# A ring of row quarters, rounding in place and turns of low halfword columns in an eight-core recurrent + ternary-FFN kernel

## The chip, the cores and the metric

The program runs on all 8 cores of one Trainium2 chip. Each core has five engines: TensorE (PE, matmuls; PEld is its weight load), VectorE (DVE), ScalarE (ACT), GpSimd (POOL) and SyncE (SP, which here only issues DMAs). The metric is the device time in microseconds of the slowest core.

## The reference, cut to what matters

```python
xn = _layernorm(x)                                   # x [4, 2048, 2048]
# attention part: selective recurrence
ssm = xn @ Wx ; gate = sigmoid(xn @ Wg + bg)
delta = softplus(delta_bias[..., :, None] + B_ssm[..., None, :])
h = exp(delta * A) * h + delta * delta               # scan over 2048 steps
y_full = (einsum(h, C) spread over heads + xn * Dp) * gate
s = y_full @ Wo
# FFN part, ternary weights, 8-bit activations, inner size 8192
def activation_quant(x):
    scale = 127.0 / clip(max(abs(x)), 1e-5)
    return clip(round(x * scale), -128, 127) / scale
def bit_linear(x, w, b):                             # x / rms(x), quantized; sign(w) * mean|w|
    return einsum(activation_quant(rmsnorm(x)), sign(w) * mean(abs(w))) + b
g = silu(bit_linear(gelu(bit_linear(xn, w1, b1)), w2, b2))
out = x + s * g
```

## The kernel before

A core owns 1024 tokens (eight tiles of 128) of one of four sequences and reads the 1024 ahead of them for the recurrence. Nothing is scheduled by a tool: each engine runs a list written by hand, and the engines meet in counting semaphores. The order on an engine is the order of its code, so an instruction that waits holds up all behind it.

The stages: (1) layer norm and quantization of the own tiles, k1 turned into k1T, and the first FFN product in groups of 16 matmuls against the signs of w1, with results stored to S1sc; (2) the recurrence, on VectorE and ScalarE, beside the rest of these groups; (3) sixteen gates of 128 columns each (`gate`, 32 matmuls each), whose product with the spread y makes yfB; (4) the projection by Wo, 32 groups u of 32 matmuls (`wo_group`), evicted by ScalarE into `sev` (`wo_evict`) and stored to ssc; (5) the rows: for each token tile t, four quarters c of the 8192 inner columns are loaded (`row<-S1sc`), scaled with the bias added (`z_step`, VectorE), Gelu (ScalarE), sum of squares (`square`, ScalarE) and largest value (`largest`, VectorE), then `row_factors` (short VectorE operations with one power on GpSimd between), rounding (`rounding`), turned on TensorE by transposes against the identity (`turn_rows(t, j)`, two PSUM banks of eight) and evicted to k2T[t] (`evict_k2`); (6) the second FFN product, `group2(q, t)`, 64 pieces q of w2 times 8 tiles t, four matmuls each, 512 groups; a piece needs its sign (ScalarE) and its sum of absolute values (VectorE); (7) the last elementwise steps.

Rows and projection are interwoven: tiles 0 and 1 are turned among the gates (TURN_MID, TURN_END), tiles 2 to 5 among projection groups (`wo_ahead(t)`, `wo_between`), tile 7 among product groups of q = 0 and 1. ROW_DVE and ROW_ACT say how many row steps each engine has done after each gate.

Rounding works by adding MAGIC, 1.5 x 2^23, to the f32 value, so that the sum has no fraction. A second VectorE operation subtracts MAGIC into a bf16 piece `k2c`, which TensorE turns (L949, read by L1166). For tiles 4 to 7 ScalarE does the adding for two of four quarters (L692). The four row quarters lie in one place each, so a quarter of the next tile is loaded only when that of this tile is rounded. k2T[5] and k2T[6] lie where yfB lies, so tile 5's evictions wait for the whole projection.

## Time and profile before

| | us |
|---|---|
| median of 3 runs | 1472.86 (1472.44 to 1517.82) |
| profiled execution, its own time | 1469.62 |
| its span on the slowest core (core 7) | 1467.9 |
| spans of the eight cores | 1457.7 to 1467.9 |
| TensorE, VectorE, ScalarE busy | 1292.2, 948.3, 859.0 |

The span runs from the first to the last instruction of the core. Busy times are those of one core; they overlap, and an engine that is idle costs only where the end waits for it. All cores do the same work.

### The profile page before, as it was taken

To read this page: it belongs to the slowest core of one execution; us is meant where nothing else is said; L and a number is where in the kernel's file an instruction comes from. 1 tells how busy PE (TensorE), PEld (TensorE's weight loads), DVE (VectorE), ACT (ScalarE), POOL (GpSimd) and SP (SyncE) were. 2 spreads that over 40 slices of the span, in tenths; PEclk is the share of its full clock that TensorE was granted. 3 is DMA by queue.
4 is the path that set the end of the run, shared out by engine and by line. 5 is a ranking of instruction groups with operands and counts; after the bars stand their busy time and mean duration, and the time that the engine had idled before them with its cause. 6 is when DMAs were issued, how large, how long until landed. Compare 5 with 4: busy or idle time off the path is not lost.

```text
span 1467.9 us, 20281 instructions; the slowest of 8 cores (1457.7 to 1467.9 us)
## 1 busy us (share of the span) xinstructions
PE 1292.2 (88%) x6980; PEld 636.4 (43%) x6980; DVE 948.3 (65%) x886; ACT 859.0 (59%) x796; POOL 61.8 (4%) x102
## 2 busy tenths in 40 slices
PE   2789898899999999999899997614999999999997
PEld 1344444444333333334345886512444444444443
DVE  6861345326999999984889864687554444442454
ACT  4643577626888988864776757788444334332111
POOL 1110001000000000000000000000001001000000
PEclk9999999999999999999999999756999999999999
DMA  9977999934455445359766586633977667654996
GB/s 295 338 227 185 331 317 326 316 121 154 152 172 171 148 154 173 113 153 251 155 129 176 180 223 159 201 146 108 321 271 257 241 217 230 237 200 157 264 296 222
DMA packets 81780, 311.55 MB, mean 212 GB/s; under 512 B 9616, under 2 KB 17808, under 8 KB 55312
## 3 DMA queue, kind: packets, MB, share of 16 engines
q1 hardware_dynamic: 51760, 230.71, 47.8%
q0 software_dynamic: 8320, 41.69, 12.5%
q10 hardware_dynamic: 21600, 37.87, 6.9%
q8 instruction: 57, 0.93, 0.3%
q14 instruction: 43, 0.35, 0.1%
HBM read 269.60 MB, written 58.72 MB: 224 GB/s over the span
## 4 chain that ended last, share of the span: by engine, by line
PE 53%; DMA 12%; issue 12%; ACT 10%; DVE 10%; ACTq 1%; POOL 0%; DVEq 0%; SPq 0%; POOLq 0%
PE pm L1223 30%; PE pm L1057 10%; DMA w1f<-w1blk 6%; PE pm L1142 5%; DVE d L856 3%; PE pm L1105 2%; PE pm L1208 2%; DMA S1sc<-ev 2%; ACT absj L496 2%; PE pm L1166 2%; DVE sl L746 2%; DMA row<-S1sc 2%; DVE d L874 1%; DMA ssc<-sev 1%; ACT a L598 1%
## 5 line engine op out<-in xcount | busy, mean ns | idle before, releaser
L1057 PE MATMUL pm<-sl,k1T 128*128 128x512 bf16 x2048 | 466.8, 384 | 22.0 <-ACT k1T L548 22.0
L1223 PE MATMUL pm<-sg,k2T 128*128 128x512 fp8e4 x2048 | 444.9, 380 | 2.2 <-DMA sg<-sgsc 2.2
L1057 PEld LDWEIGHTS pm<-sl,k1T 128*128 128x128 bf16 x2048 | 195.8, 99 | 283.5 <-issue 68.3
L1223 PEld LDWEIGHTS pm<-sg,k2T 128*128 128x128 bf16 x2048 | 200.6, 98 | 244.4 <-issue 5.8
L988 DVE TENSOR_REDUCE aw<-w2f 128x1 f32<-128x2048 f32 x64 | 145.8, 2285 | 128.0 <-DMA w2f<-w2blk 127.8
L718 ACT ACTIVATE sg<-w2f 128x2048 fp8e4<-128x2048 f32 x46 | 87.9, 1910 | 165.0 <-PE pm L1223 154.7
L1142 PE MATMUL pm<-xnT_ow,WgB 128*128 128x512 bf16 x512 | 115.5, 383 | 3.3 <-DVE yfB L971 3.3
L1208 PE MATMUL pm<-WoB,yfB 128*128 128x256 bf16 x1024 | 114.4, 274 | 3.2 <-DVE yfB L971 3.1
L1166 PE MATMUL pm<-eyeb_t,k2c 128*128 128x128 bf16 x512 | 41.7, 242 | 77.7 <-DVE k2c L949 68.4
L1208 PEld LDWEIGHTS pm<-WoB,yfB 128*128 128x128 bf16 x1024 | 100.1, 98 | 15.5 <-issue 3.7
L496 ACT ACTIVATE absj<-w1f 128x2048 int8<-128x2048 f32 x48 | 91.1, 1898 | 11.9 <-DMA w1f<-w1blk 5.5
L651 ACT ACTIVATE k2T<-pm 128x1024 bf16<-128x1024 bf16 x64 | 61.9, 1022 | 41.2 <-PE pm L1166 41.2
L908 DVE SCALAR_TENSOR_TENSOR row<-row,a1col,b1B_t 128x2048 f32<-128x2048 f32 x32 | 74.6, 2348 | 16.5 <-DMA row<-S1sc 16.0
L754 DVE TENSOR_SCALAR ev<-pm 128x512 f32<-128x512 f32 x64 | 43.8, 685 | 62.0 <-PE pm L1057 52.2
L746 DVE TENSOR_SCALAR sl<-w1f 128x2048 bf16<-128x2048 f32 x48 | 58.1, 1210 | 32.9 <-DMA w1f<-w1blk 30.0
L598 ACT ACTIVATE a<-d,At_t 128x1024 f32<-128x1024 f32 x64 | 73.5, 1149 | 9.5 <-ACT d L594 0.4
L856 DVE TENSOR_TENSOR d<-eB,pm 128x1024 f32<-128x1024 f32 x64 | 77.5, 1210 | 2.4 <-PE pm L1117 2.3
L594 ACT ACTIVATE d<-d 128x1024 f32<-128x1024 f32 x64 | 67.1, 1049 | 18.1 <-ACT ev L515 14.1
L1142 PEld LDWEIGHTS pm<-xnT_ow,WgB 128*128 128x128 bf16 x512 | 49.3, 99 | 63.4 <-issue 8.6
L864 DVE TENSOR_TENSOR_SCAN d<-a,d,d 128x1024 f32<-128x1024 f32 x32 | 75.1, 2347 | 1.4 <-ACT d L600 1.1
L864 DVE TENSOR_TENSOR_SCAN d<-a,d 128x1024 f32<-128x1024 f32 x32 | 73.1, 2286 | 1.5 <-ACT d L600 1.2
L732 ACT ACTIVATE zb<-zb 128x512 f32<-128x512 f32 x32 | 20.1, 630 | 91.8 <-DVE zb L1031 91.8
(112 smaller groups left out, 1205.1 us busy)
## 6 DMA issues: line engine op xcount, KB each, us to landing
w1f<-w1blk SPq DMA_DIRECT2D x80, 1024.0 KB, 8.7
w2f<-w2blk SPq DMA_DIRECT2D x64, 1024.0 KB, 6.7
S1sc<-ev ACTq DMA_DIRECT2D x128, 256.0 KB, 3.6
row<-S1sc SPq DMA_DIRECT2D x32, 1024.0 KB, 7.4
xt<-x_sh POOLq DMA_DIRECT2D x8, 1024.0 KB, 10.5
WgB<-Wg POOLq DMA_DIRECT2D x16, 512.0 KB, 6.5
WoB<-Wo POOLq DMA_DIRECT2D x8, 1024.0 KB, 13.1
ssc<-sev SPq DMA_DIRECT2D x32, 256.0 KB, 2.5
```

The costliest lines, as they stand in the source:

```text
L496: e.activation(out=absj[:], in_=w1f[i % 3][:], func=AF.Abs, accum_out=aw1[:, q:q + 1]).then_inc(abs1, 1)
L598: e.activation(out=a[:], in_=d[:], func=AF.Exp, scale=At[:, h:h + 1]).then_inc(ex_done, 1)
L718: e.activation(out=sg2[q % 4][:], in_=w2f[i % 3][:], func=AF.Sign, saturate=False).then_inc(sgn2, 1)
L746: e.tensor_scalar(out=sl_of(ib)[:, (q % 4) * 2048:(q % 4 + 1) * 2048], in0=w1f[i % 3][:], scalar1=TINY, scalar2=-TINY, op0=ALU.min, op1=AL ...
L856: e.tensor_mul(d_t[r % 6][:], eB[:, half * TOWN:(half + 1) * TOWN], pm[:, 2048:3072]).then_inc(dm_done, 1)
L864: e.tensor_tensor_scan(out=d[:], data0=a_t[r % 3][:], data1=d[:], initial=d_t[(r - 1) % 6][:, TOWN - 1:TOWN] if r % 2 else 0.0, op0=ALU.mu ...
L908: e.scalar_tensor_tensor(out=rc, in0=rc, scalar=a1col[:, t:t + 1], in1=b1B[:, c * 2048:(c + 1) * 2048], op0=ALU.mult, op1=ALU.add).then_in ...
L988: e.reduce_sum(out=aw1[:, 64 + q:65 + q], in_=w2f[i % 3][:], axis=AX.X, apply_absolute_value=True).then_inc(abs2, 1)
L1057: m = e.matmul(bank(n % 4), k1T[:, k * TOWN + t * 128:k * TOWN + (t + 1) * 128], sl_of(ib)[:, k * 512:(k + 1) * 512], start=(k == 0), stop ...
L1142: m = e.matmul(gate_banks(c)[:, tc * 512:(tc + 1) * 512], WgB[wg_place(c)][:, k * 128:(k + 1) * 128], xnT_ow[:, k * TOWN + tc * 512:k * TO ...
L1208: m = e.matmul(wo_bank(u)[:, h * 256:(h + 1) * 256], yfB[:, k * TOWN + t * 128:k * TOWN + (t + 1) * 128], wo_place(p)[:, k * 256:(k + 1) * ...
L1223: m = e.matmul(bank2(t), k2T[t][:, ic * 128:(ic + 1) * 128], sg2[q % 4][:, c * 512:(c + 1) * 512], start=(ic == 0), stop=(ic == 63))
```

## The change

Rounding: MAGIC is raised by LOW = 16384, so that the low 16 bits of each rounded word are 16384 plus the integer. VectorE rounds all four quarters in place and subtracts nothing. The transposes read these low halves as bf16 with a step of two elements; they pass the bits through, and the evictions read PSUM as int16, add -16384 and write bf16. k1 is handled alike, with two buffers vq and no k1b. Of each tile's eight turned banks VectorE evicts the last two, ScalarE the first six.

Rows: five quarters form a ring (`row_piece`), so the first quarter of the next tile is loaded ahead; a quarter's place is free when the one of five before is turned. Squares of one quarter follow its Gelu at once, and z steps and maxima alternate.

Gate: sigmoid(v) is taken as (1 + tanh(v/2)) / 2; yfB is (tanh + 1) * sf, and the projection's evictions scale by 0.5.

Projection: 3, 4, 4 and 14 groups stand ahead of tiles 2, 3, 4 and 5 (before: 5, 7, 7, 7), with half groups behind the single turns of tiles 2 to 4, and group 31 behind the first turn of tile 5. Stores of `sev` go from SyncE's queue to ScalarE's, with two buffers for three.

w2: four pieces are loaded early into one place, one after the other, and 24 product groups (q = 0 to 3, tiles 0 to 5) stand among the turns of tiles 5, 6 and 7.

```diff
-MAGIC = 12582912.0
+LOW = 16384.0
+MAGIC = 12582912.0 + LOW
...
-    ROW_DVE = [0, 1, 2, 4, 7, 10] + [2 * c for c in range(6, 16)]
...
-
...
-    TURN_END = {7: (0, 1), 8: (0, 3), 13: (1, 0), 14: (1, 2)}
+    ROW_DVE = [0, 1, 5, 7, 10, 13, 16, 17, 20, 22, 25, 28, 31, 32, 35, 37]
...
+
...
+    TURN_END = {6: (0, 0), 7: (0, 2), 12: (1, 0), 13: (1, 2)}
+
+    def wo_between(t):
+
+        return {2: (3, 4), 3: (9, 10), 4: (15, 16)}[t]
 
     def wo_ahead(t):
 
-        return {2: range(0, 5), 3: range(7, 14), 4: range(16, 23), 5: range(25, 32)}.get(t, range(0))
-
-    def wo_between(t, j):
-
-        return {(2, 0): 5, (2, 2): 6, (3, 0): 14, (3, 2): 15, (4, 0): 23, (4, 2): 24}.get((t, j))
-
-
...
+        return {2: range(0, 3), 3: range(5, 9), 4: range(11, 15), 5: range(17, 31)}[t]
+
+    WO_EVICT = {35: (0,), 36: (1,), 38: (2,), 40: (3,), 43: (4,), 45: (5,), 47: (6,), 49: (7,), 50: (8,), 52: (9,), 56: (10,),
...
+    SIGN_AT = {78: 0, 89: 1, 98: 2, 103: 3}
+    ABS_AT = {93: 0, 97: 1, 108: 2, 112: 3}
...
-        vq = sb("vq", 190 * KB, D, F32)
-        k1b = [sb(f"k1b{i}", (198 + 4 * i) * KB, D, BF16) for i in range(2)]
+        vq = [sb(f"vq{i}", (190 + 8 * i) * KB, D, F32) for i in range(2)]
+        vq_low = [v.bitcast(BF16) for v in vq]
...
-        row = sb("row", 102 * KB, INNER, F32)
-        k2c = [sb(f"k2c{i}", (134 + 2 * i) * KB, 1024, BF16) for i in range(4)]
-        sqd = sb("sqd", 134 * KB, 2048, BF16)
-        sev = [sb("sev0", 140 * KB, 512, F32), sb("sev1", 2 * KB, 512, F32), sb("sev2", 4 * KB, 512, F32)]
+        row = sb("row", 102 * KB, 5 * 2048, F32)
+        row_low = row.bitcast(BF16)
+        sqj = [sb(f"sqj{t}", at * KB, 2048, I8) for t, at in enumerate((38, 54, 203, 86, 142, 134, 2, 2))]
...
+        def low_halves(words, k):
+
+            return words[:, k * 256:(k + 1) * 256:2]
+
+        def row_piece(t, c):
+            at = (4 * t + c) % 5
+            return row[:, at * 2048:(at + 1) * 2048]
+        def w2_place(i):
+
+            return w2f[2] if i < 4 else w2f[(i - 4) % 3]
...
+            def row_load(n):
+                if n == 4:
+                    e.wait_ge(py_done, 32)
+                elif n >= 5:
+                    e.wait_ge(tp_done, 2 * (n - 5) + 2)
+                if n == 24:
+                    e.wait_ge(sq2_done, 24)
+                t, c = n // 4, n % 4
+                e.dma_start(out=row_piece(t, c), in_=S1_hbm[t][:, c * 2048:(c + 1) * 2048]).then_inc(row_in[n % 5], 16)
+
+            def w2_load(i):
+                if i == 0:
+                    e.wait_ge(wo_done, 28)
+                elif w2_before(i) is None:
+                    e.wait_ge(z_done, 32)
+                else:
+                    e.wait_ge(sgn2, SIGNS2[w2_before(i)])
+                    e.wait_ge(abs2, w2_before(i) + 1)
+                    if KEPT2[w2_before(i)]:
+                        e.wait_ge(sgk_set, KEPT2[w2_before(i)])
+                e.dma_start(out=w2_place(i)[:], in_=w2_hbm[ORDER2[i]]).then_inc(w2_in[i % 3], 16)
+
+            for n in range(25):
+                if n in (2, 3):
+                    b1_load(n)
+                row_load(n)
+            w2_load(0)
+            for n in range(25, 29):
+                row_load(n)
+            w2_load(1)
+            w2_load(2)
+            for n in range(29, 32):
+                row_load(n)
+            w2_load(3)
+
             def b2_load(db):
...
-                t, i = j // 16, j % 16
-                if i < 4:
-                    gelu(t, i)
-                elif i < 8:
-                    square(t, i - 4)
+                if j == 0:
+                    return gelu(0, 0)
+                t, i = (j - 1) // 14, (j - 1) % 14
+                if i == 7:
+                    if t < 7:
+                        gelu(t + 1, 0)
+                elif i >= 8:
+                    evict_k2(t, i - 8)
+                elif i % 2:
+                    gelu(t, (i + 1) // 2)
                 else:
-                    evict_k2(t, i - 8)
+                    square(t, i // 2)
 
             for c in range(16):
                 e.wait_ge(pg_done, c + 1)
-                e.activation(out=gate_banks(c), in_=gate_banks(c), func=AF.Sigmoid, bias=bgc[:, c:c + 1]).then_inc(gt_done, 1)
+                if c == 0:
+                    e.wait_ge(dve_set, 2)
+                e.activation(out=gate_banks(c), in_=gate_banks(c), func=AF.Tanh, scale=0.5,
+                             bias=bgh[:, c:c + 1]).then_inc(gt_done, 1)
...
-                e.tensor_scalar(out=vq[:], in0=vq[:], scalar1=c_(18), scalar2=MAGIC, op0=ALU.mult,
-                                op1=ALU.add).then_inc(st, 1)
-                ns += 5
-                e.wait_ge(st, ns)
-                if L >= 2:
-                    e.wait_ge(trk_done, 2 * (L - 1))
-                e.tensor_scalar(out=k1b[L % 2][:], in0=vq[:], scalar1=MAGIC, scalar2=None,
-                                op0=ALU.subtract).then_inc(k1_done, 1)
+                ns += 4
+                e.tensor_scalar(out=vq[L % 2][:], in0=vq[L % 2][:], scalar1=c_(18), scalar2=MAGIC, op0=ALU.mult,
...
             def rounding(t, c):
-                rc = row[:, c * 2048:(c + 1) * 2048]
-                if t >= 4 and c % 2:
-                    e.wait_ge(q1a_done, 2 * (t - 4) + c // 2 + 1)
-                else:
-                    e.tensor_scalar(out=rc, in0=rc, scalar1=hs[:, 13:14], scalar2=MAGIC, op0=ALU.mult,
-                                    op1=ALU.add).then_inc(q1_done, 1)
-                    e.wait_ge(q1_done, 4 * t + c + 1 if t < 4 else 16 + 2 * (t - 4) + c // 2 + 1)
-                for p in range(2):
-                    n = 8 * t + 2 * c + p
-                    if n >= 16:
-                        e.wait_ge(tp_done, n - 2)
-                    elif n >= 4:
-                        e.wait_ge(tp_done, n - 3)
-                    e.tensor_scalar(out=k2c_place(n)[:], in0=row[:, (2 * c + p) * 1024:(2 * c + p + 1) * 1024],
-                                    scalar1=MAGIC, scalar2=None, op0=ALU.subtract).then_inc(q2_done, 1)
+                e.wait_ge(sq2_done, 4 * t + 4)
+                e.tensor_scalar(out=row_piece(t, c), in0=row_piece(t, c), scalar1=hs[:, 13:14], scalar2=MAGIC, op0=ALU.mult,
+                                op1=ALU.add).then_inc(q2_done, 1)
+
+            def evict_k2(t, p):
+                n = 8 * t + p
+                if t == 4:
+                    e.wait_ge(wo_done, 8)
+                if t == 5:
+                    e.wait_ge(wo_done, 32)
+                e.wait_ge(tp_done, n + 1)
+                e.tensor_scalar(out=k2T[t][:, p * 1024:(p + 1) * 1024], in0=bank_int(4 + n % 2), scalar1=-LOW, scalar2=None,
+                                op0=ALU.add).then_inc(tev_d, 1)
+
+            def abs_sum2(i):
+                e.wait_ge(*w2_ready(i))
+                e.reduce_sum(out=aw1[:, 64 + ORDER2[i]:65 + ORDER2[i]], in_=w2_place(i)[:], axis=AX.X,
+                             apply_absolute_value=True).then_inc(abs2, 1)
 
             def row_step(j):
-                t, i = j // 13, j % 13
-                if i < 4:
-                    z_step(t, i)
-                elif i < 8:
-                    largest(t, i - 4)
-                elif i == 8:
+                if j == 0:
+                    return z_step(0, 0)
+                t, i = (j - 1) // 15, (j - 1) % 15
+                if i in (1, 2):
+                    if t >= 1:
+                        evict_k2(t - 1, 5 + i)
+                elif i in (3, 4, 6):
+                    z_step(t, (1, 2, 0, 3)[i - 3])
+                elif i in (0, 5, 7, 8):
+                    largest(t, (0, 1, 2, 3)[(0, 5, 7, 8).index(i)])
+                elif i == 9:
+                    if t < 7:
+                        z_step(t + 1, 0)
+                elif i == 10:
                     row_factors(t)
                 else:
...
-            for t in range(2, 8):
+            for t in range(2, 5):
                 for u in wo_ahead(t):
                     wo_group(u)
                 for j in range(4):
                     turn_rows(t, j)
-                    if t == 7:
-
-                        if j % 2 == 0:
-                            e.wait_ge(sgn2, j // 2 + 1)
-                        for t2 in range(3 * (j % 2), 3 * (j % 2) + 3):
-                            group2(j // 2, t2)
-                    if wo_between(t, j) is not None:
-                        wo_group(wo_between(t, j))
-            for q in range(2):
+                    wo_half(wo_between(t)[j // 2], j % 2)
+            for u in wo_ahead(5):
+                wo_group(u)
+            turn_rows(5, 0)
+            wo_group(31)
+            turn_rows(5, 1)
+            e.wait_ge(sgn2, 1)
+            group2(0, 0)
+            group2(0, 1)
+            turn_rows(5, 2)
+            group2(0, 2)
+            group2(0, 3)
+            turn_rows(5, 3)
+            group2(0, 4)
+            group2(0, 5)
+            e.wait_ge(sgn2, 2)
+            for t in range(3):
+                group2(1, t)
+            for j in range(4):
+                turn_rows(6, j)
+                if j < 3:
+                    group2(1, 3 + j)
+            e.wait_ge(sgn2, 3)
+            for t in range(6):
+                group2(2, t)
+            for j in range(4):
+                turn_rows(7, j)
+                if j == 0:
+                    e.wait_ge(sgn2, 4)
+                if j < 3:
+                    group2(3, 2 * j)
+                    group2(3, 2 * j + 1)
+            for q in range(4):
                 for t in (6, 7):
                     group2(q, t)```

TensorE, at the turns of row tiles 4 (its last) and 5. `row` and `k2c` are what is turned, k2T_1xx the turned tile, sg a sign piece. Before:

```order
326 L1166 MATMUL pm<-eyeb_t,k2c_119 128x128 x8
327 L1208 MATMUL pm<-WoB_128,yfB 128x256 x32
328 L1166 MATMUL pm<-eyeb_t,k2c_120 128x128 x8
329 L1166 MATMUL pm<-eyeb_t,k2c_118 128x128 x8
330 L1208 MATMUL pm<-WoB_128,yfB 128x256 x96
331 L1208 MATMUL pm<-WoB_129,yfB 128x256 x128
332 L1166 MATMUL pm<-eyeb_t,k2c_119 128x128 x8
333 L1166 MATMUL pm<-eyeb_t,k2c_120 128x128 x8
```

After:

```order
310 L1210 MATMUL pm<-eyeb_t,row 128x128 x16
311 L1250 MATMUL pm<-WoB_129,yfB 128x256 x112
312 L1250 MATMUL pm<-WoB_130,yfB 128x256 x128
313 L1250 MATMUL pm<-WoB_129,yfB 128x256 x128
314 L1250 MATMUL pm<-WoB_130,yfB 128x256 x96
315 L1210 MATMUL pm<-eyeb_t,row 128x128 x16
316 L1250 MATMUL pm<-WoB_130,yfB 128x256 x32
317 L1210 MATMUL pm<-eyeb_t,row 128x128 x16
318 L1271 MATMUL pm<-sg_0_142,k2T_131 128x512 x4
319 L1271 MATMUL pm<-sg_0_142,k2T_132 128x512 x4
320 L1210 MATMUL pm<-eyeb_t,row 128x128 x16
```

Ahead of tile 5 stood 7 groups (224 matmuls), now 14 and the last half group of tile 4 (464); the rest of the projection is one group behind the first turn, and product groups follow.

VectorE, one steady tile. Before, from one tile's z steps to its first subtractions:

```order
568 L908 SCALAR_TENSOR_TENSOR row<-row,a1col,b1B_t 128x2048 x4
569 L913 TENSOR_REDUCE hs<-row 128x1 x4
570 L919 TENSOR_REDUCE hs<-hs 128x1
571 L921 TENSOR_REDUCE hs<-hs 128x1
572 L923 TENSOR_SCALAR hs<-hs 128x1
573 L926 TENSOR_SCALAR a1col<-hs 128x1
574 L929 RECIPROCAL hs<-a1col 128x1
575 L931 TENSOR_SCALAR hs<-hs 128x1
576 L940 TENSOR_SCALAR row<-row,hs 128x2048
577 L949 TENSOR_SCALAR k2c_119<-row 128x1024
578 L949 TENSOR_SCALAR k2c_120<-row 128x1024
```

After, from the rounding of tile 3 to that of tile 4, the factor chain left out:

```order
515 L970 TENSOR_SCALAR row<-row,hs 128x2048 x4
516 L946 TENSOR_REDUCE hs<-row 128x1
517 L980 TENSOR_SCALAR k2T_134<-pm 128x1024 x2
518 L941 SCALAR_TENSOR_TENSOR row<-row,a1col,b1B_t 128x2048 x2
519 L946 TENSOR_REDUCE hs<-row 128x1
520 L941 SCALAR_TENSOR_TENSOR row<-row,a1col,b1B_t 128x2048
521 L946 TENSOR_REDUCE hs<-row 128x1 x2
522 L941 SCALAR_TENSOR_TENSOR row<-row,a1col,b1B_t 128x2048
```

The subtractions are gone; two evictions of the tile before stand behind the first maximum and ahead of the z steps.

ScalarE, behind the last projection evictions (`sev`), where tile 5's turned banks wait. After:

```order
655 L671 ACTIVATE sev_126<-pm 128x512
656 L663 DMA ssc<-sev_125 128x2x256
657 L663 DMA ssc<-sev_126 128x2x256
658 L737 ACTIVATE sg_0_142<-w2f_141 128x2048
659 L703 ACTIVATE k2T_136<-pm 128x1024 x6
```

The sign of w2 piece 0 now stands ahead of tile 5's evictions; before, L651's evictions (k2T_135 there) followed the sev evictions directly.

## Rows read from the trace of the kernel before

**Rows 1.** The page, part 1: busy us, share of the span, instructions.

```profile
PE 1292.2 (88%) x6980; PEld 636.4 (43%) x6980; DVE 948.3 (65%) x886; ACT 859.0 (59%) x796; POOL 61.8 (4%) x102
```

**Rows 2.** Stretches: length, busy PE, PEld, DVE, ACT, POOL; clock, DMA share, GB/s.

```profile
60.00:140.00 80.00, 71.06 (x369) 33.66 (x367) 40.52 (x62) 33.94 (x30) 6.85 (x7) 0.96 0.80 238
140.00:285.00 145.00, 126.85 (x744) 63.95 (x743) 62.84 (x103) 98.74 (x99) 8.28 (x14) 0.95 0.95 314
...
795.00:943.00 148.00, 126.12 (x1216) 111.85 (x1216) 101.93 (x91) 102.58 (x106) 4.69 (x8) 0.96 0.67 182
943.00:1024.00 81.00, 27.98 (x229) 19.84 (x230) 62.90 (x59) 67.76 (x56) 1.08 (x2) 0.59 0.42 149
1024.00:1461.00 437.00, 434.74 (x2017) 196.82 (x2014) 209.45 (x167) 146.07 (x108) 17.28 (x32) 1.00 0.74 244
```

**Rows 3.** Waits of TensorE, 657 to 1025 us: total, times, longest.

```profile
PE pm L1166 <- DVE k2c L949: 68.4, 7, 24.0
```

**Rows 4.** VectorE in order of time, tiles 2, 5, 6, 7: start, us.

```profile
812.17 1.29 DVE L940 TENSOR_SCALAR row<-row,hs 128x2048 f32<-128x2048 f32 x1
...
941.11 1.29 DVE L940 TENSOR_SCALAR row<-row,hs 128x2048 f32<-128x2048 f32 x1
...
976.07 1.29 DVE L940 TENSOR_SCALAR row<-row,hs 128x2048 f32<-128x2048 f32 x1
...
1005.36 0.16 DVE L921 TENSOR_REDUCE hs<-hs 128x1 f32<-128x4 f32 x1 [1.25 <-ACT sqd L641]
...
1007.54 1.29 DVE L940 TENSOR_SCALAR row<-row,hs 128x2048 f32<-128x2048 f32 x1
```

**Rows 5.** TensorE in order of time: first projection groups, turns, the product.

```profile
795.31 17.63 PE L1208 MATMUL pm<-WoB,yfB 128*128 128x256 bf16 x160 [3.11 <-DVE yfB L971]
...
943.52 1.86 PE L1166 MATMUL pm<-eyeb_t,k2c 128*128 128x128 bf16 x16 [8.96 <-DVE k2c L949]
...
1023.07 1.06 PE L1166 MATMUL pm<-eyeb_t,k2c 128*128 128x128 bf16 x16
...
1433.04 27.85 PE L1223 MATMUL pm<-sg,k2T 128*128 128x512 fp8e4 x128 [2.15 <-DMA sg<-sgsc]
```

**Rows 6.** Groups of VectorE, 0 to 300 us: a subtraction, a bf16 copy from PSUM.

```profile
L814 DVE TENSOR_SCALAR k1b<-vq 128x2048 bf16<-128x2048 f32 x8 | 9.8, 1227 | 1.3 <-DVE vq L808 1.1
...
L761 DVE COPY xnT_ow<-pm 128x1024 bf16<-128x1024 bf16 x8 | 5.5, 692 | 16.4 <-PE pm L1067 16.4
```

**Rows 7.** Groups by form, 660 to 1050 us: busy, mean ns, idle before.

```profile
L908 DVE SCALAR_TENSOR_TENSOR row<-row,a1col,b1B_t 128x2048 f32<-128x2048 f32 x32 | 74.6, 2348 | 16.5 <-DMA row<-S1sc 16.0
L913 DVE TENSOR_REDUCE hs<-row 128x1 f32<-128x2048 f32 x32 | 71.4, 2278 | 2.3 <-ACT row L630 2.3
L651 ACT ACTIVATE k2T<-pm 128x1024 bf16<-128x1024 bf16 x64 | 61.9, 1022 | 41.2 <-PE pm L1166 41.2
...
L949 DVE TENSOR_SCALAR k2c<-row 128x1024 bf16<-128x1024 f32 x64 | 42.2, 692 | 17.9 <-PE pm L1166 13.6 <-DVE row L940 4.0
...
L940 DVE TENSOR_SCALAR row<-row,hs 128x2048 f32<-128x2048 f32 x24 | 30.8, 1283 | 0.7
...
L664 ACT ACT_TABLE_LOAD x7 | 9.0, 1283 | 7.7 <-PE pm L1142 7.6
L630 ACT ACT_TABLE_LOAD x7 | 9.0, 1283 | 11.7 <-DVE row L908 11.7
...
L680 ACT ACTIVATE sg<-w2f 128x2048 fp8e4<-128x2048 f32 x2 | 3.7, 1894 | 0.0
```

**Rows 8.** DMA issues, KB, us to landing: at 852 to 861, 903 to 907, 926 to 943.

```profile
row<-S1sc SPq DMA_DIRECT2D x4, 1024.0 KB, 8.4
...
row<-S1sc SPq DMA_DIRECT2D x2, 1024.0 KB, 16.5
...
ssc<-sev SPq DMA_DIRECT2D x2, 256.0 KB, 17.3
...
ssc<-sev SPq DMA_DIRECT2D x7, 256.0 KB, 2.5
```

287 lines of the change are left out of this document (135 added, 152 removed).

## The prediction

> **What bounds the kernel now.** I read the busy shares first: TensorE works 88% of the span and no other engine passes 65% [rows 1]. Then the stretches, to see where the missing 12% lie. From 1024 us on TensorE is busy 434.7 of 437 us; from 795 to 943 it is busy 126.1 of 148; from 943 to 1024 only 28.0 of 81, at a granted clock of 0.59, which is little above the lower level (1.2 GHz) of the two [rows 2]. That last stretch is the hole. The waits say what is missing there: 68.4 us in 7 waits for VectorE's k2c, the rounded row pieces, the longest 24.0 us [rows 3]. So the end is set like this: once row tile 7 is turned, TensorE runs the rest of the second FFN product without a gap. Whatever brings the last turn forward counts in full, and so does every product group done before it. The start times of a tile's first rounding (812.2, 941.1, 976.1, 1007.5) show the pace of the row tiles, 31 to 35 us at the end [rows 4]; VectorE with its chain sets it.
>
> I call R(t) the start of tile t's first rounding, T5 the first turn of tile 5 (before: 943.5 [rows 5]) and take the stages in order.
>
> **Front part, 0 to 657.** VectorE loses one 1.23 us pass and its 0.18 us wait for each of eight row tiles [rows 6], 1.4 x 8 = 11 us. In the first three tiles TensorE follows VectorE; later it has four product groups per tile and is the longer one (71.1 of 80 us busy), and behind it DMA is 0.95 busy from 140 to 285 [rows 2]. So only some 3 x 1.4 = 4 us can be handed on, and the full DMA may take it back. Bounds 0 and 11; I take 3 us, near the lower end, because the DMA row is the nearest to what follows. The tiny halving of bgc is one 128x16 operation, nothing. VectorE is filled in the recurrence, which is unchanged.
>
> **The gates, 657 to 795.** Tanh stands in the set of Gelu if the seven table loads ahead of the gate and the seven ahead of Gelu go; each is 1.28 us, 18 us of ScalarE together [rows 7]. ScalarE is not what TensorE waits for here. The steps are also dealt out anew (ROW_DVE, ROW_ACT). A gate costs TensorE 7.3 us and VectorE 2.5, which leaves room for two row operations of 2.3. Walking the slots, tile 0 can be turned some 5 us earlier, tile 1's first turn waits about 3 us behind gate 12, and projection group 0 still waits for the last gate product. I keep 795.3 [rows 5] as the start of the projection; 4 us either way.
>
> **VectorE's bill for a row tile.** Before: four z steps (2.35), four maxima (2.28), roundings (1.28) and eight 0.69 us subtractions. The subtractions go, 42.2 us in all. All four roundings are now VectorE's (eight more, 10.3 us), and two of eight turned banks are evicted there. An int16 read from PSUM is not in this trace; the nearest rows are its bf16 copy of the same shape, 0.69 us [rows 6], and at the other end one that gets no speed-up from 16 bits, double that, 1.4 us. I take 0.69: +11 us for sixteen. Net 21 us less. The new steady period is 4 x 2.35 + 4 x 2.28 + 4 x 1.28 + 2 x 0.69 + 2.2 (the factor chain, from L921 to L940 [rows 4]) = 27.2 us, and a new wait: VectorE must evict banks 6 and 7 of the tile before it may go on, and these come last from TensorE. The four turns lie between half groups of the projection: 1.3 + 4 x 1.06 + 3 x 1.77 = 10.9 us after R, while VectorE is free at 5.1 + 2.3 = 7.4. That is 3.5 us of wait, so 30.7 us a tile. The ring lends only one quarter ahead: quarters 1 to 3 are still loaded after the turn of the same quarter of the tile before. They have 10 us; landing took 8.4 us where the queue held rows alone and 16.5 next to a WoB load [rows 8].
>
> **Tiles 2 to 4 and T5.** After 795.3 VectorE has three z, three maxima and the factors left: 16.1 us, R(2) = 811.4, then R(3) = 842.1, R(4) = 872.8. TensorE: a projection group is 17.63 / 5 = 3.53 us [rows 5]. Three groups to 805.9, wait until 811.4 + 1.3 = 812.7; tile 2 (four turns, four half groups) 11.3, four groups 14.1, wait until 843.4; the same again, 874.1, to 885.4. Now the fourteen groups ahead of tile 5: 49.4 us, T5 = 934.8. Rows are ready by R(5), near 910, so TensorE is the late one. T5 comes 8.7 us earlier than before.
>
> **T5 to the last turn.** Turn 0 and group 31 end at 939.4. ScalarE then has its last projection eviction (0.6), the new w2 sign (1.9 by [rows 7], L680) and two evictions of about 1 us each (L651) before turn 1 has a free bank: turn 1 ends near 945, and with two product groups (1.7) and a turn (1.1), twice, tile 5 is turned at 950.6. In the code of before no sign stood ahead of these evictions. VectorE: two evictions, then two w2 sums of 2.28, four z, three maxima and the factors, 24.4 us, R(6) = 975. Before it was 976.1: the gain is eaten, since the z steps wait behind the evictions and the two sums are new in this chain (before, all w2 sums came after the rows). For tile 6 TensorE is at the lower clock after its wait, as in [rows 5] (a turn 1.86): 1.3 + 4 x 1.9 + 3 x 1.7 = 14.0, evictions 1.4, then 2 sums, 3 z, 3 maxima, factors, 20.7: R(7) = 1011.2, against 1007.5. The last turn ends 1.3 + 1.9 + 3.4 + 3 x 1.06 + 4 x 0.87 = 13.3 us later, 1024.5, and the groups of tiles 6 and 7 wait 1.5 us more for VectorE's last evictions, since no group stands behind the last turn any more: 1026.
>
> **The rest.** Before, 12 product groups of 512 stood ahead of the last turn's end (1024.1), and 500 took 436.8 us to 1460.9, 0.874 each [rows 5]. Now 24 stand ahead, in time when TensorE idled: 488 x 0.874 = 426.5. The w2 pieces for q = 4 can be loaded once z is done (1002) and land before 1026, so no gap there. End of TensorE 1452.5, the tail of 7.0 us as before: 1459.5, less the 3 of the front: 1456.5, against 1467.9. That is **11.4 us less**. The profiled execution took 1469.6, with 1.7 us around its span; the median of the runs is 1472.86. So 1472.9 - 11.4 = **1461 us**, 0.8% less. A measurement of this kernel tells apart about 2%, so this counts as no change.
>
> **A rule against it.** The turns read the low halves of the f32 words, every second bf16, as stationary operand; every turn in this trace reads packed columns, and 16 take 1.06 us [rows 5]. The Trainium skill, page "TensorE: Matmul & The Clock Gate", section "Weight-path perf modes — Fast Weight Load (FWL) and DoubleRow", says that weights are read 32 bits at a time, two bf16 for one, and also that the pattern may be packed or strided. Its page "SBUF — State Buffer", section "Door 1: The DMA port swizzle", has consecutive accesses to one 16-byte line at full speed; four of these columns lie in such a line, so by it the stride is free. No run here shows either yet. By the second the sum stays as it is, by the first the slower rival below comes about.
>
> **Rivals.**
> - *VectorE's relief passes in full.* For it: VectorE's k2c is the wait. Then 21 us less of VectorE, 10.4 us of earlier groups and 3 of the front all count: 34 us, **1438**. Against it: the fourteen groups make TensorE the late one at T5, and the chain behind was recounted above. 0.17.
> - *Strided turns are slow (slower than before).* If a turn costs double, +1.06 us, TensorE loses 8 x 1.06 in the gates, 12 x 1.06 in tiles 2 to 4 (there VectorE waits for them as well, so the waits don't absorb it), and 4 x 1.06 in each of tiles 5 to 7: 8.5 + 12.7 + 12.7 = 34 us, **1495**. It decides from 11.4 / 32 = 0.36 us a turn: above 1.4 us each the kernel is slower than before. Nothing in the trace shows a strided read, so 0.12.
> - *The burst of projection evictions jams.* Groups 21 to 31 are evicted in one go, with two buffers, each waiting for the store two before it; at 2.5 us a store [rows 8] a pair is paced at 3.1 us, just under TensorE's 3.53. But a store took 17.3 us next to row and WoB loads [rows 8]. One such landing adds 15 us to T5: **1476**. The stores are now in ScalarE's queue, ahead of nothing, and few rows load then: 0.13.
> - *My walk*, 1461: 0.58; by itself 1450 to 1472 (gates 4, front 3, evictions at 1.4 us 4, WoB landings 2 to 3).
>
> **Range and chances.** 1440 to 1483 holds the walk, the jam and the nearer half of the two outer cases. Faster by over 2% (below 1443.4): the first rival, 0.16. Slower by over 2% (above 1502.3): only strided turns dearer than double, 0.03. Within 2%: 0.81.
>
> **What would show it.** A turn of 16 still 1.06 us at the higher clock; no table load between gate and Gelu; T5 near 935 (less 3); tile starts 30 to 31 us apart for 2 to 4, near 972 and 1008 for 6 and 7; the last turn near 1021; TensorE without gaps after it. I am wrong if int16 evictions or strided turns are dear, if fourteen groups are not back to back, or if the front part gives more than 3 us.

## The result, and the profile after

The changed kernel took **1505.03 us** (median of 4 runs, 1502.09 to 1511.07) beside 1476.14 for the kernel before on the same chip: a ratio of **1.021, 95% interval 1.0158 to 1.0261**. Forecast were 1461 us and a range of 1440 to 1483. It is slower, by some 2%, and outside the range. The profiled execution had a span of 1500.5 us on core 0, 32.6 more than before. In what follows kernels are compared by their ratio to the kernel before, run on the same chip; runs in which one die was disturbed are left out of the ratios, though they move some medians, so spans of the profiled execution stand beside the ratios.

The engines' work shrank as the diff promises. The page of the changed kernel, busy us, share, instructions:

```profile
PE 1305.1 (87%) x6980; PEld 642.2 (43%) x6980; DVE 915.2 (61%) x839; ACT 813.2 (54%) x759; POOL 62.6 (4%) x101
```

Against [rows 1] VectorE does 33 us less and ScalarE 46 us less. So the loss is in waiting. The stretches of the changed kernel, columns as in [rows 2], cut at its own first projection group, first turn of tile 5 and last turn:

```profile
60.00:140.00 80.00, 67.97 (x354) 32.28 (x353) 33.27 (x55) 33.57 (x29) 6.85 (x7) 0.94 0.76 226
140.00:285.00 145.00, 127.90 (x738) 63.74 (x736) 62.42 (x103) 96.07 (x98) 9.54 (x14) 0.95 0.95 312
801.00:971.00 170.00, 131.17 (x1181) 114.26 (x1182) 96.69 (x77) 87.66 (x89) 5.01 (x9) 0.87 0.57 156
971.00:1068.00 97.00, 45.61 (x326) 27.73 (x323) 55.25 (x44) 56.95 (x51) 1.09 (x2) 0.72 0.46 160
1068.00:1490.00 422.00, 418.50 (x1939) 189.58 (x1940) 202.12 (x162) 139.99 (x103) 17.35 (x32) 1.00 0.74 241
```

The product behind the last turn is as dense as before (418.5 of 422 us). The two stretches ahead of it have grown: 170 us for 148, and 97 for 81, although the second holds 12 product groups more. The rest of the loss is the start of the projection, 801.1 for 795.3 [rows 5]. TensorE in order of time shows where, and answers to [rows 5]:

```profile
801.14 12.13 PE L1250 MATMUL pm<-WoB,yfB 128*128 128x256 bf16 x96 [3.55 <-DVE yfB L1015]
...
834.70 1.92 PE L1210 MATMUL pm<-eyeb_t,row 128*128 128x128 bf16 x16 [7.03 <-ACT k2T L703]
...
905.16 1.86 PE L1210 MATMUL pm<-eyeb_t,row 128*128 128x128 bf16 x16 [14.96 <-DVE row L970]
...
920.74 50.82 PE L1250 MATMUL pm<-WoB,yfB 128*128 128x256 bf16 x464
971.40 1.06 PE L1210 MATMUL pm<-eyeb_t,row 128*128 128x128 bf16 x16
972.29 3.66 PE L1250 MATMUL pm<-WoB,yfB 128*128 128x256 bf16 x32
990.09 1.92 PE L1210 MATMUL pm<-eyeb_t,row 128*128 128x128 bf16 x16 [14.14 <-ACT k2T L703]
...
1066.48 1.06 PE L1210 MATMUL pm<-eyeb_t,row 128*128 128x128 bf16 x16
```

Two new waits of TensorE are for ScalarE's bank evictions, k2T L703: 7.03 us ahead of tile 2's fourth turn, 14.14 ahead of tile 5's second. T5 comes at 971.4 (before 943.5) and the last turn ends at 1067.5 (before 1024.1), 43.4 us later; the 12 groups done ahead of it give 12 x 0.874 = 10.5 us back, which leaves 32.9, about the difference of the spans (32.6).

VectorE in order of time, for [rows 4], with its own evictions (L980) of tiles 2, 3 and 5:

```profile
816.50 4.88 DVE L970 TENSOR_SCALAR row<-row,hs 128x2048 f32<-128x2048 f32 x4 [0.17 <-DVE hs L964]
835.82 0.69 DVE L980 TENSOR_SCALAR k2T<-pm 128x1024 bf16<-128x1024 int16 x1 [12.25 <-PE pm L1210]
...
859.02 4.87 DVE L970 TENSOR_SCALAR row<-row,hs 128x2048 f32<-128x2048 f32 x4 [0.17 <-DVE hs L964]
874.15 1.29 DVE L980 TENSOR_SCALAR k2T<-pm 128x1024 bf16<-128x1024 int16 x2 [8.05 <-PE pm L1210]
903.62 4.87 DVE L970 TENSOR_SCALAR row<-row,hs 128x2048 f32<-128x2048 f32 x4 [0.18 <-DVE hs L964]
...
998.64 1.29 DVE L980 TENSOR_SCALAR k2T<-pm 128x1024 bf16<-128x1024 int16 x2 [38.90 <-PE pm L1210]
```

The tiles start 42.5 and 44.6 us apart, where 30.7 were forecast: VectorE waits 12.25 and 8.05 us for banks that TensorE turns late. In tile 2 TensorE turns late because of ScalarE. ScalarE from 814 to 836 us:

```profile
814.50 0.38 ACTq L663 DMA_DIRECT2D ssc<-sev  x1
816.16 0.58 ACT L671 ACTIVATE sev<-pm 128x512 f32<-128x512 f32 x1
819.15 1.94 ACT L703 ACTIVATE k2T<-pm 128x1024 bf16<-128x1024 int16 x2 [2.41 <-PE pm L1210]
820.22 0.37 ACTq L663 DMA_DIRECT2D ssc<-sev  x1
820.98 0.60 ACT L671 ACTIVATE sev<-pm 128x512 f32<-128x512 f32 x1
822.93 1.94 ACT L703 ACTIVATE k2T<-pm 128x1024 bf16<-128x1024 int16 x2 [1.35 <-PE pm L1210]
832.99 0.60 ACT L671 ACTIVATE sev<-pm 128x512 f32<-128x512 f32 x1 [8.12 <-DMA ssc<-sev]
833.06 0.37 ACTq L663 DMA_DIRECT2D ssc<-sev  x1
833.53 1.94 ACT L703 ACTIVATE k2T<-pm 128x1024 bf16<-128x1024 int16 x2
```

This is how a landing gets into the chain. The pieces are counted from 0; the buffer of piece 1 is also that of piece 3. The store of piece 1 is issued only at 820.22, behind the wait of the next piece's eviction; the eviction of piece 3 needs that very buffer and stands 8.12 us until the store has landed; behind it in ScalarE's order stands the eviction of the banks (833.53), for which the fourth turn waits (834.70), for which VectorE waits (835.82), and its z steps wait behind that.

Tiles 3 and 4 lose their time in two other places. There the eviction ahead of the banks waits not for a landing but for a half group that TensorE does only behind its turn (5.00 us in tile 3, 4.89 in tile 4), and the landings stand ahead of ScalarE's row steps, so that VectorE waits for a Gelu:

```profile
868.61 0.60 ACT L671 ACTIVATE sev<-pm 128x512 f32<-128x512 f32 x1 [5.00 <-PE pm L1250]
...
883.95 0.60 ACT L671 ACTIVATE sev<-pm 128x512 f32<-128x512 f32 x1 [4.86 <-DMA ssc<-sev]
```

```profile
886.51 2.29 DVE L946 TENSOR_REDUCE hs<-row 128x1 f32<-128x2048 f32 x1 [6.55 <-ACT row L679]
```

In the order of the code a ring of two with the store one piece late is a ring of one: each eviction waits for the landing of a store issued behind the eviction just before it. The sum of ScalarE's waits for stores between 657 and 1080 us, first of the kernel before, then of the changed one (in all, times, longest):

```profile
ACT sev L625 <- DMA ssc<-sev: 19.8, 5, 9.4
```

```profile
ACT sev L671 <- DMA ssc<-sev: 55.9, 16, 8.1
```

A landing of these stores took 2.1, 2.4 and 12.7 us in the changed kernel (least, median, most), and 2.1, 2.5 and 17.4 before: these stores are no slower, they are waited for more often.

### The profile page after: what moved, and what is told of

Same layout as the page of the kernel before. It is cut to its first block, busy times and chain, and to the rows that moved or that the text cites. A ratio compares the mean times of both kernels' runs of the same rounds, so it can differ in the third digit from the quotient of the medians.

```text
span 1500.5 us, 20096 instructions; the slowest of 8 cores (1483.8 to 1500.5 us)
## 1 busy us (share of the span) xinstructions
PE 1305.1 (87%) x6980; PEld 642.2 (43%) x6980; DVE 915.2 (61%) x839; ACT 813.2 (54%) x759; POOL 62.6 (4%) x101
## 4 chain that ended last, share of the span: by engine, by line
PE 51%; DMA 15%; DVE 13%; issue 12%; ACT 8%; ACTq 1%; POOL 0%; DVEq 0%; SPq 0%; POOLq 0%
PE pm L1271 29%; PE pm L1100 10%; DMA w1f<-w1blk 6%; DMA ssc<-sev 5%; PE pm L1185 4%; DVE d L887 3%; PE pm L1148 2%; DVE row L941 2%; DMA S1sc<-ev 2%; PE pm L1210 2%; DVE sl L782 2%; ACT absj L534 2%; DVE d L905 1%; DMA WgB<-Wg 1%; ACT row L679 1%
## 5 line engine op out<-in xcount | busy, mean ns | idle before, releaser
L1271 PE MATMUL pm<-sg,k2T 128*128 128x512 fp8e4 x2048 | 450.3, 382 | 18.7 <-ACT sg L737 14.5
L1271 PEld LDWEIGHTS pm<-sg,k2T 128*128 128x128 bf16 x2048 | 201.0, 99 | 262.2 <-issue 26.7
L757 ACT ACTIVATE sg<-w2f 128x2048 fp8e4<-128x2048 f32 x44 | 84.0, 1910 | 160.7 <-PE pm L1271 146.9
L1250 PE MATMUL pm<-WoB,yfB 128*128 128x256 bf16 x1024 | 121.9, 283 | 3.6 <-DVE yfB L1015 3.6
L1185 PE MATMUL pm<-xnT_ow,WgB 128*128 128x512 bf16 x512 | 116.2, 385 | 0.3 <-DMA WgB<-Wg 0.3
L1210 PE MATMUL pm<-eyeb_t,row 128*128 128x128 bf16 x512 | 42.3, 246 | 81.9 <-DVE row L970 55.9
L1250 PEld LDWEIGHTS pm<-WoB,yfB 128*128 128x128 bf16 x1024 | 103.4, 102 | 18.8 <-issue 3.8
L679 ACT ACTIVATE row<-row 128x2048 f32<-128x2048 f32 x32 | 61.0, 1906 | 46.3 <-DVE row L941 46.3
L946 DVE TENSOR_REDUCE hs<-row 128x1 f32<-128x2048 f32 x32 | 72.7, 2280 | 20.6 <-ACT row L679 20.6
L941 DVE SCALAR_TENSOR_TENSOR row<-row,a1col,b1B_t 128x2048 f32<-128x2048 f32 x32 | 74.6, 2343 | 7.0 <-DMA row<-S1sc 6.9
L895 DVE TENSOR_TENSOR_SCAN d<-a,d,d 128x1024 f32<-128x1024 f32 x32 | 75.1, 2348 | 1.9 <-ACT d L639 1.1
L1210 PEld LDWEIGHTS pm<-eyeb_t,row 128*128 128x128 bf16 x512 | 37.5, 112 | 90.6 <-issue 87.7
L1185 PEld LDWEIGHTS pm<-xnT_ow,WgB 128*128 128x128 bf16 x512 | 49.5, 99 | 61.0 <-issue 6.6
## 6 DMA issues: line engine op xcount, KB each, us to landing
w1f<-w1blk SPq DMA_DIRECT2D x80, 1024.0 KB, 8.9
w2f<-w2blk SPq DMA_DIRECT2D x64, 1024.0 KB, 6.6
S1sc<-ev ACTq DMA_DIRECT2D x128, 256.0 KB, 3.6
row<-S1sc SPq DMA_DIRECT2D x32, 1024.0 KB, 6.8
xt<-x_sh POOLq DMA_DIRECT2D x8, 1024.0 KB, 10.2
WoB<-Wo POOLq DMA_DIRECT2D x8, 1024.0 KB, 11.0
ssc<-sev ACTq DMA_DIRECT2D x32, 256.0 KB, 2.4
```

What stands on the lines that cost most here:

```text
L679: e.activation(out=row_piece(t, c), in_=row_piece(t, c), func=AF.Gelu).then_inc(ge_done, 1)
L757: e.activation(out=sg2[q % 4][:], in_=w2_place(i)[:], func=AF.Sign, saturate=False).then_inc(sgn2, 1)
L941: e.scalar_tensor_tensor(out=row_piece(t, c), in0=row_piece(t, c), scalar=a1col[:, t:t + 1], in1=b1B[:, c * 2048:(c + 1) * 2048], op0=ALU. ...
L1185: m = e.matmul(gate_banks(c)[:, tc * 512:(tc + 1) * 512], WgB[wg_place(c)][:, k * 128:(k + 1) * 128], xnT_ow[:, k * TOWN + tc * 512:k * TO ...
L1210: m = e.transpose(bank_bf(4 + n % 2)[:, k * 128:(k + 1) * 128], low_halves(row_low[:, at:at + 4096], 8 * (n % 2) + k), eyeb[:])
L1250: m = e.matmul(wo_bank(u)[:, h * 256:(h + 1) * 256], yfB[:, k * TOWN + t * 128:k * TOWN + (t + 1) * 128], wo_place(p)[:, k * 256:(k + 1) * ...
```

## The experiments

Three theories stood at the outset. A: the landings of the stores hold ScalarE. B: TensorE is late with fourteen groups ahead of tile 5, by itself. C: VectorE's two bank evictions stretch its period.

**1. Store behind its own eviction.**

```
-                if u >= 1:
-                    wo_store(u - 1)
-                if u == 31:
-                    wo_store(31)
+                wo_store(u)
```

> The changed kernel with one difference: the store of a projection piece is issued right behind its own eviction, not behind the next one, so an eviction waits for a store that had a whole eviction more to land. Theory A (the two-deep ring of sev with late stores holds ScalarE, 55.9 us of waits for ssc, and with it the bank evictions): waits for ssc fall from 55.9 to under 30 us, the 13 evictions ahead of tile 5's turn 1 end 8 us earlier, tile 2's fourth turn 3 us earlier; time 1505 - 15 = 1490. Theory B (TensorE is simply late with the fourteen groups ahead of tile 5, and VectorE's period sets tiles 2 to 4): same waits or fewer, time within 3 us of 1505. Theory C (VectorE's two bank evictions in its chain are what lengthens the period): no change either, 1505.

Measured: ratio **1.0105** (1.0063 to 1.0147), span 1493.6. The waits for ssc fell to

```profile
ACT sev L671 <- DMA ssc<-sev: 19.1, 8, 6.6
```

A's first half holds, 11 to 15 us. In the trace it comes from the burst alone: from T5 to turn 1 pass 8.8 us for 18.7, while tiles 2 to 4 still start 42.5 and 43.9 us apart.

**2. No projection eviction among the bank evictions of tiles 2 to 4; 3. both.**

```
-    WO_EVICT = {35: (0,), 36: (1,), 38: (2,), 40: (3,), 43: (4,), ... 50: (8,), 52: (9,), 56: (10,), ...
+    WO_EVICT = {35: (0,), 36: (1,), 42: (2, 3), 43: (4,), ... 56: (8, 9), 57: (10,), ... 70: (15, 16), ...
```

> The changed kernel with one difference: no projection eviction stands between the bank evictions of tiles 2, 3 and 4 in ScalarE's order; those of the two groups between the turns come after the tile's last bank. Theory A (in the order of ScalarE a projection eviction that waits for a landing, or for a half group that TensorE does only behind the turn, holds the bank evictions): VectorE's wait for its banks in tiles 2 to 4 (L980, about 12 us each) falls to under 6, starts of tile roundings 2 to 4 stand 34 to 37 us apart instead of 42.5 and 44.9; time 1505 - 15 = 1490. Theories B and C: within 3 us of 1505.

> Both differences of the two kernels before this one: stores behind their own eviction, and no projection eviction among the bank evictions of tiles 2 to 4. Theory A: the two causes lie in different stretches (turns of tiles 2 to 4; the burst ahead of tile 5) and add up to 22 to 25 us: 1480 to 1483. Theories B and C: 1505.

Measured: **1.0211** (1.0155 to 1.0266), span 1508.9, for the order alone, and **1.012** (1.0078 to 1.0162), span 1491.7, for both: nothing on top of experiment 1. VectorE's wait for its banks did fall to 5 us a tile (5.34, 4.80, 5.04), yet its tiles still started 42 and 47 us apart, since the landings came back as waits in the row steps: in the second kernel ScalarE waited 60.1 us for ssc. My expectation of 15 us for the order was wrong, and so was that of 22 to 25 us for both; with landings in place a wait only changes the place where it shows.

**4. Six groups ahead of tiles 3 and 4, ten ahead of tile 5** (`wo_ahead`, `wo_between`, WO_EVICT to match), on top of 3.

> The kernel with both differences, and the projection groups dealt out anew: six ahead of tiles 3 and 4 each instead of four, ten ahead of tile 5 instead of fourteen. Theory A with tiles 3 and 4 paced by VectorE: the four groups (14 us) fall into time in which TensorE waits, tile 5's first turn comes 10 to 14 us earlier, 1480 - 10 = 1470. Theory B expects the same 14 us, and all of it: 1491. If the pace of tiles 2 to 4 is TensorE's after all, nothing changes against the kernel without it.

Measured: **1.0085** (1.0048 to 1.0121), span 1495.0. Some 5 us at best, and the intervals of 3 and 4 overlap almost wholly. Both theories had wanted more, A 10 to 14 us and B 14. That the median, 1491.84, is B's 1491 is luck: B started from 1505, and experiment 3 stood at 1496.6 already.

**5. Four bf16 buffers in the same 4 KB, stores late as in the changed kernel.** The sums are kept in bf16.

```
-        sev = [sb(f"sev{i}", (2 + 2 * i) * KB, 512, F32) for i in range(2)]
+        sev = [sb(f"sev{i}", (2 + i) * KB, 512, BF16) for i in range(4)]
...
```

> The changed kernel with sev as four buffers of bf16 in the 4 KB in which two of f32 stood (its sums are kept in bf16, so each store and each later load of them carries half the bytes, and the semaphores of the first product's stores serve them); orders and late stores as in the changed kernel, whose eviction now waits for a store three evictions back. Theory A (landings of the stores are what holds ScalarE, whose bank evictions and row steps stand behind): waits for ssc fall from 55.9 us to under 5, tile 2's fourth turn comes 7 us earlier, bank evictions of tile 5 10 us earlier, and the ScalarE row steps of tiles 3 to 5 lose 4 to 6 us each, which the store-order experiments could not free; time 1505 - 25 = 1480 (1475 to 1485). Theory B (TensorE's fourteen groups ahead of tile 5 are late by themselves): tile 5's first turn is bound by the stream of 464 matmuls, so only what tiles 2 to 4 gain counts: 1490 to 1494, no better than the store behind its own eviction, 1494. Theory C (VectorE's evictions): 1494 as well.

Measured: **0.9979** (0.9958 to 1.0), span 1476.1: 2.3% under the changed kernel, 34 us by the ratios; the spans of the two profiled executions differ by 24 us, and their means over the eight cores by 26.5, about the 25 that A had asked for. ScalarE's waits for ssc have shrunk to a single one of 3.4 us, and those for a projection group are what is left:

```profile
ACT sev L670 <- PE pm L1250: 36.1, 13, 5.1
```

**6. The same with six, six and ten groups**, and with the order of experiment 2.

> The kernel with four bf16 buffers, and the projection groups dealt six, six and ten ahead of tiles 3, 4 and 5 (in place of four, four, fourteen), the evictions between the turns behind the tile's banks: the redistribution that gained only 3 to 5 us while stores held ScalarE. Theory A: with the landings gone tiles 3 and 4 are paced by VectorE (31 to 35 us), the four groups fill TensorE's waits there and tile 5 starts as its rows are ready: another 10 us off, about 1470, level with or under the kernel before (its ratio 0.99 to 1.00). Theory B: 1480, 14 us under the kernel with fourteen. Theory C: VectorE's two evictions stretch the period to 40 us whatever the stores do: no better than 1488.

Measured: **0.9929** (0.9901 to 0.9957), span 1461.8. C falls as the cause of the loss: VectorE's evictions are there unchanged. What the six, six and ten groups bring by themselves is read against experiment 11, which has the order alone.

**7. The kernel before with two buffers and late stores.** Three things change together, as in the change itself: two buffers for three, ScalarE issues the stores instead of SyncE, and each is issued one piece late.

> The kernel before with one part of the change alone: sev has two buffers instead of three, and ScalarE issues the store of a piece behind the next piece's eviction, where SyncE issued it. Theory A: waits for ssc rise from 19.8 us to 45 or more, and the kernel before gets slower by 10 to 20 us: ratio 1.007 to 1.014. Theories B and C: within 3 us, ratio 0.998 to 1.002.

Measured: **1.0137** (1.01 to 1.0174), span 1490.5, with

```profile
ACT sev L624 <- DMA ssc<-sev: 44.7, 11, 11.2
```

The handling of the stores, put alone into the other kernel, costs 20 us there. With experiment 5 this settles A. What the move from SyncE's queue to ScalarE's does by itself was not run.

**8. Two bf16 buffers: half the bytes, the same depth.**

> The changed kernel with its sums kept in bf16, but still two buffers: each store carries half the bytes, and an eviction still waits for its predecessor's landing. It parts the two things that the four bf16 buffers changed together. If the depth of the ring was the matter: a store's landing is mostly fixed time (2.3 us at least) and queueing beside row and WoB loads, so waits for ssc stay above 40 us and the time at 1495 to 1503, within 10 us of the changed kernel. If the bytes were the matter: waits under 15 us, 1475 to 1480.

Measured: **1.0132** (1.0085 to 1.0179), span 1496.0, waits for ssc

```profile
ACT sev L671 <- DMA ssc<-sev: 51.5, 13, 9.5
```

So of the 2.3% of experiment 5 some 0.8 go with the bytes and 1.5 with the depth, by the middles of the intervals; the interval of this kernel overlaps that of the changed one, so the part of the bytes is not clear of noise. Nor is 1496.0 a clean span: in this execution cores 2 and 3 had a granted clock of 0.81 from 914 to 975 us, where the changed kernel's core 0 had 1.00 from 920 to 971, and the 464 matmuls took 61.1 us for 50.8:

```profile
914.13 61.09 PE L1250 MATMUL pm<-WoB,yfB 128*128 128x256 bf16 x464
```

On the other six cores the stretch from the first projection group to the end of the last turn takes 256.2 us (mean), for 264.5 in the changed kernel and 241.0 in experiment 5: 8.3 us with the bytes, 15.2 with the depth, the same shares.

**9. The kernel before with four bf16 buffers** (stores with SyncE).

> The kernel before with four bf16 buffers for the sums in place of three of f32; its stores stay with SyncE. It shows what the rest of the change (in-place rounding, tanh gate, ring of five, early w2 pieces, the moved groups) is worth once neither side waits for stores. Before, ScalarE waited 19.8 us for ssc, in 5 waits. Theory A, with the mechanism of the forecast: some 3 to 8 us less than before, 1467 to 1472 (ratio 0.995 to 0.998), so that the change proper, at 1474 with fourteen groups and 1464 with ten, is worth -5 to +7 us. If stores never bound the kernel before: 0.998 to 1.002.

Measured: **0.9927** (0.9897 to 0.9956), span 1463.3. More than expected: the four bf16 buffers are worth 0.7% even there. ScalarE's waits for ssc fall only from 19.8 to 13.0 us, and the later loads of the sums are halved too, so not all of it need be waits for stores. The fair comparison of the rest of the change is this kernel beside experiment 5: 0.9979 to 0.9927. **Without any trouble with stores, the change as it stands is still not faster than what it replaces**; with ten groups and the other order (experiment 6) it is level.

**10. First sign behind tile 5's first two bank evictions, first w2 sum ahead of VectorE's evictions of tile 5**, on top of 6 (SIGN_AT 78 to 80, ABS_AT 93 to 91).

> The kernel with four bf16 buffers and six, six, ten groups, and two steps of the early w2 pieces moved: the first sign behind tile 5's first two bank evictions instead of ahead of them, the first sum (2.28 us) ahead of VectorE's evictions of tile 5, where VectorE waits 17.6 us, instead of behind them in the chain to tile 6. By the forecast's own account of the stretch from tile 5 to the last turn (sign 1.9 us ahead of turn 1, two sums in the chain) 4 us come off: 1460. If that chain is not what sets the last turn: within 1.5 us of 1464.

Measured: **0.9923** (0.9895 to 0.9952), span 1458.7. The intervals of 6 and 10 overlap almost wholly. The stretch from the first projection group to the last turn is 3.6 us shorter in the mean of the eight cores, but their ranges overlap as well; the 4 us are not shown.

**11. Experiment 5 with the order of experiment 2.**

> The kernel with four bf16 buffers and fourteen groups ahead of tile 5, with one difference: no projection eviction between the bank evictions of tiles 2 to 4 (in the two-buffer kernel that order alone had changed nothing, since the landings came back as waits of the row steps). In the four-buffer kernel VectorE still waits 9.3 and 8.0 us in tiles 3 and 4 for its banks, because ScalarE's evictions there wait for half groups that TensorE does behind the turn. Theory A with the order as a second, smaller cause: some 4 us in each of tiles 3 and 4, tile 5's first turn 8 us earlier: 1474 - 8 = 1466. If the order only moves ScalarE's work to another place of the same chain: 1472 to 1476.

Measured: **0.9953** (0.9933 to 0.9972), span 1460.6. The intervals of 5 and 11 still overlap, but the traces agree with it: tiles 2 to 4 start 35.3 and 33.4 us apart (33.1 and 40.3 in 5), T5 is at 944.05 (951.80), and the stretch from the first projection group to the last turn is 7.0 us shorter in the mean of the eight cores, with no overlap of their ranges. Experiment 6, which differs from this one only in where the groups stand, is another 0.24% lower, and its interval overlaps this one. VectorE and TensorE of this kernel in order of time:

```profile
812.28 4.87 DVE L970 TENSOR_SCALAR row<-row,hs 128x2048 f32<-128x2048 f32 x4 [0.18 <-DVE hs L964]
...
847.60 4.87 DVE L970 TENSOR_SCALAR row<-row,hs 128x2048 f32<-128x2048 f32 x4 [0.18 <-DVE hs L964]
...
881.04 4.87 DVE L970 TENSOR_SCALAR row<-row,hs 128x2048 f32<-128x2048 f32 x4 [0.18 <-DVE hs L964]
```

```profile
893.40 50.82 PE L1250 MATMUL pm<-WoB,yfB 128*128 128x256 bf16 x464
944.05 1.06 PE L1210 MATMUL pm<-eyeb_t,row 128*128 128x128 bf16 x16
...
952.91 1.93 PE L1210 MATMUL pm<-eyeb_t,row 128*128 128x128 bf16 x16 [4.30 <-ACT k2T L703]
...
1029.52 1.06 PE L1210 MATMUL pm<-eyeb_t,row 128*128 128x128 bf16 x16
```

**12. The kernel before with four bf16 buffers and the tanh gate alone.**

```
-  e.activation(out=gate_banks(c), in_=gate_banks(c), func=AF.Sigmoid, bias=bgc[:, c:c + 1]) ...
+  e.activation(out=gate_banks(c), in_=gate_banks(c), func=AF.Tanh, scale=0.5, bias=bgh[:, c:c + 1]) ...
...
```

The product with sf adds 1 to the tanh, and the sums' evictions scale by 0.5.

> The kernel before with four bf16 buffers, and of the change proper the tanh gate alone (sigmoid written as half of one plus tanh, the half taken in the sums' eviction). It takes thirteen of fourteen 1.28 us table loads from ScalarE, 17 us. The forecast put their worth at nothing, as ScalarE is not what TensorE waits for between 657 and 795: ratio to the kernel before unchanged at 0.993 (0.991 to 0.995). If table loads did stand in the chain of tiles 0 and 1: 2 to 4 us less, 0.990 to 0.991.

Measured: **0.9884** (0.9832 to 0.9936), span 1456.6, the lowest ratio of all. Its interval overlaps that of 9. In the traces the gain is plain: from the first gate to the first projection group the eight cores take 137.2 us before (mean), 137.0 in 9, and 129.7 here, on every core within 0.2. TensorE waited in this stretch, first in 9 and then in 12:

```profile
PE pm L1141 <- DVE yfB L970: 5.2, 3, 1.9
PE pm L1165 <- DVE k2c L948: 3.5, 2, 3.2
PE pm L1152 <- DVE sf L966: 0.7, 1, 0.7
```

```profile
PE pm L1213 <- DVE yfB L975: 3.1, 1, 3.1
PE pm L1147 <- DMA WgB<-Wg: 1.7, 1, 1.7
```

(the 3.1 is the wait for the last gate product, which both have). The gate's own pass takes as long as before (1086 ns, 1087 in 9), and so does VectorE's product with it (1224, 1221); what has gone is thirteen table loads of 1283 ns. So table loads on ScalarE did stand in the chain of tiles 0 and 1, although VectorE is the engine that TensorE's waits name there.

**13. Turns of tiles 0 and 1 where the kernel before has them**, on top of 10. In the changed kernel this stretch takes 139.4 us (mean of eight), 2 more than before.

```
-    TURN_MID = {7: (0, 1), 8: (0, 3), 13: (1, 1), 14: (1, 3)}
-    TURN_END = {6: (0, 0), 7: (0, 2), 12: (1, 0), 13: (1, 2)}
+    TURN_MID = {7: (0, 0), 8: (0, 2), 14: (1, 1), 15: (1, 3)}
+    TURN_END = {7: (0, 1), 8: (0, 3), 13: (1, 0), 14: (1, 2)}
...
```

ROW_DVE is changed in one entry and ROW_ACT in six, to match.

> The kernel with four bf16 buffers, ten groups and the moved sum, and the turns of tiles 0 and 1 placed where the kernel before has them, half a gate later (with ScalarE's bank evictions dealt to the gates behind them). In the traces the stretch from the first gate to the first projection group takes 137.2 us before (mean of 8 cores), 129.7 with the tanh gate alone, and 139.4 with the whole change, where TensorE waits 7.1 us at two turns for VectorE's rounding. If that placement gives the tanh gate's gain back, the stretch falls to 131 to 133 us, the two waits go, and the kernel from 1461 to 1454 (ratio 0.987 to 0.989). If VectorE's dealing (all four roundings, the ring) is what makes it late, the waits only move to the gates behind: 138 us or more, 1459 to 1462.

Measured: **0.9966** (0.994 to 0.9992), span 1465.9, and 140.7 us for the stretch (mean of eight, 137.3 to 143.1). The first branch of the expectation fell, and the time is above the second as well. The changed kernel waited, in this stretch,

```profile
PE pm L1210 <- DVE row L970: 7.1, 2, 3.6
```

and that wait is indeed gone, but in its place stand

```profile
PE pm L1185 <- DMA WgB<-Wg: 4.8, 1, 4.8
PE pm L1210 <- ACT k2T L703: 4.2, 3, 1.9
```

I put the second of these down to how I dealt ScalarE's evictions to the gates; no run shows it. What the stretch would take without it, why gate 7's weights land late here, and with it what takes back the tanh gate's 7.5 us in the changed kernel, stays open.

The stretches of the profiled executions side by side, in us, means of the eight cores: the gates (first gate to first projection group), projection and turns (first projection group to the end of the last turn), and what is left of the span.

| kernel | gates | projection and turns | rest |
|---|---|---|---|
| before | 137.2 | 227.3 | 444.7 |
| changed | 139.4 | 264.5 | 433.2 |
| 1, store behind its own eviction | 139.7 | 255.8 | 433.6 |
| 5, four bf16 buffers | 139.6 | 241.0 | 432.3 |
| 11, and the order | 139.5 | 234.0 | 430.7 |
| 6, and ten groups | 138.8 | 231.6 | 430.4 |
| 9, before with four bf16 buffers | 137.0 | 220.6 | 442.4 |
| 12, and the tanh gate | 129.7 | 219.8 | 443.9 |

Beside 9, the changed kernel with four buffers (5) wins 10 us in the rest, where it has 12 product groups fewer to do, and loses 20 in projection and turns and 2.6 in the gates.

## Why the prediction was wrong, point by point

Times by core 0's trace of the changed kernel against the walk.

- **Which step failed.** The walk gave an eviction of `sev` its 0.6 us and no wait: in "Tiles 2 to 4 and T5", with its period of 30.7 us, and in "T5 to the last turn". The burst, a rival that I had given 0.13, had the landings but placed them at T5 alone, and its text said that the stores are "in ScalarE's queue, ahead of nothing". What the runs showed: ScalarE waits 55.9 us for landings, 16 times; these waits stand ahead of bank evictions in tile 2, of the row steps of tiles 3 to 5, and, in the burst, of the bank evictions of tile 5. R(3) to T5 fell behind by 11.8, 13.9 and 5.8 us (42.5, 44.6, 67.8 us for 30.7, 30.7, 62.0); T5 to turn 1 took 18.7 us for some 9. That is 41 of the 44 us between the forecast span and the one measured (1456.5, 1500.5). The rival's arithmetic failed too: I paced a pair of stores at 3.1 us, as if two were on their way at once, but with the store issued a piece late only one is: the last eleven evictions start over 33.7 us (952.33 to 985.98), 27.7 of them waits for landings. From R(2) to turn 1 the walk has 132.5 us and the changed kernel took 173.6; four bf16 buffers make it 148.5 (experiment 5), and the order of the evictions on top 140.6 (experiment 11), each on its slowest core. So of the 41 us some 25 go with the stores, 8 with the order, and 8 lie in the walk's own sums. [rows 8] had the numbers; the diff had the order.
- **The period had no wait of VectorE for ScalarE.** The kernel before had such waits, and they are as large in the changed one; tiles 2 to 5 start 43 us apart before ((941.1 - 812.2) / 3 [rows 4]), which the prediction passes over when it speaks of 31 to 35 us at the end. VectorE, 657 to 1080 us, first before, then changed:

```profile
DVE hs L921 <- ACT sqd L641: 20.2, 6, 6.1
```

```profile
DVE hs L946 <- ACT row L679: 20.6, 9, 6.5
```

- **The order of evictions and turns.** The walk let evictions run beside the half groups. ScalarE's evictions wait there for half groups behind the turn (5.00 and 4.89 us in tiles 3 and 4). Experiments 5 and 11 put this at 0.3% by the ratios, which overlap, and at 7.0 us by the traces.
- **What the walk is worth with both removed.** Experiment 11, 1460.6 us of span: R(2) 812.3 (forecast 811.4), R(3) 847.6 (842.1), R(4) 881.0 (872.8), T5 944.05 (934.8), turn 1 at 8.9 us behind T5 (9.2), last turn's end 1030.6 (1024.5). The period is still some 4 us too short in the walk, 35.3 and 33.4 for 30.7: VectorE waits 5.36 and 4.78 us for its banks where the walk has 3.5, and 3.6 and 2.2 us for ScalarE's Gelu where it has nothing. R(4) to T5 is 63.0 for 62.0; behind T5 the chain held to 3 us.
- **TensorE late at T5 with fourteen groups.** Right as a mechanism in this chain: the 464 matmuls run without a gap from 920.74 to T5, and in the changed kernel this is where its chain runs. But it is not what the loss came from: once stores and order are out of the way, standing four of the fourteen groups ahead of tiles 3 and 4 brings 0.24%, within the noise (experiments 11 and 6).
- **Front part, 3 us.** Not seen. The first gate starts at 655.8 us (mean of eight cores) after and 654.5 before, with 14 and 9 us between cores. TensorE's waits of the first 285 us grew for ScalarE's k1T, from 22.0 to 26.0 us, while those for VectorE's k1 fell only from 19.9 to 18.2.
- **Gates, 0 with 4 us either way.** Within the bound (+2.2 us), but by luck. I wrote that ScalarE is not what TensorE waits for there and put the table loads at nothing; experiment 12 shows them worth 7.5 us in the older order. In the changed kernel that gain is gone; the new dealing and turns of tiles 0 and 1 are what is left to explain it, but experiment 13 did not bring it back.
- **int16 evictions, in-place rounding.** Right: 686 ns for VectorE's (taken: 0.69 us), 1020 for ScalarE's.
- **Strided turns.** The rival with 0.12 did not come. Sixteen turns in a row take 1.06 us at the higher clock, as packed ones do in [rows 5]. The Trainium skill, "SBUF — State Buffer", section "Door 1: The DMA port swizzle", has consecutive accesses within one 16-byte line at full bandwidth; the 1.06 us are in keeping with it. Whether the reading of weights 32 bits at a time, which the Trainium skill, "TensorE: Matmul & The Clock Gate", section "Weight-path perf modes — Fast Weight Load (FWL) and DoubleRow", states, was at work in either kernel, no run here shows.
- **The tail.** Right: 433.0 us from the last turn's end to the end of the span, 435 forecast.

So the ledger from the forecast span to the one measured closes: R(2) 5 us late, the 41 us from there to turn 1, 3 us less from turn 1 to the last turn, 2 less behind it, and the 3 of the front that did not come: 44. The rival of the burst named the right cause and the right sign against the walk, with 15 us for the 25 to 34 of experiment 5, since it looked at one stretch only.

## What to carry to other kernels

Count the depth of a ring from the place where the transfer is issued, not from the number of buffers: two buffers with the store issued one piece late work as one, and the landing (here 2.1 to 12.7 us) is then in the path of all that stands behind the eviction on its engine. When a change takes work from engines and in the same breath thins out buffers to make room, give the buffers their price first; here four bf16 buffers in the same place gave back 34 us by the ratios, and even then the freed work bought nothing. And test the parts alone: the tanh gate, which had been put at nothing, took 7.5 us out of the gates in the older order and stands in the kernel with the lowest ratio, 0.9884. The in-place rounding, the ring of five and the early w2 pieces were not run alone, so what each is worth stays open.

## What the runs showed of the hardware

- A transpose whose stationary operand is every second bf16 of a row costs what a packed one does: 246 ns is the mean of one over all 512 of them, at both clocks, for 242 in the kernel before, and sixteen in a row at the higher clock take 1.06 us in both.
- VectorE moves 128x1024 int16 from PSUM to bf16 in 686 ns, as it does bf16 (692 ns, [rows 6]), with an addition in it.
- Halving the bytes of a 128x512 store (256 KB to 128 KB) moved its median landing from 2.4 to 1.8 us and its longest from 12.7 to 14.0 (experiment 8); in experiment 5, with the same 128 KB, they are 3.0 and 10.3. So the long landings are not a matter of its own size. In the kernel before the one of 17.3 us stood beside row loads of 16.5 [rows 8].
- ScalarE's sequencer issues a store ahead of the engine: at 833.06 the store leaves while the eviction that started at 832.99 still runs. Where the store stands behind its own eviction (experiment 1), the next instruction starts 0.54 us after the eviction's end, as behind the last two stores of the changed kernel (0.55 us at 987.12); with the late store it starts at once (833.53).
